# A graph attention layer: one operation over eight slots in place of two over four, in three steps of each tile

### What does this kernel compute?

```python
h = jnp.maximum(_layernorm(x, axis=-1), 0.0)
w_m = (efeat @ W_msg + b_msg).reshape(E, 16, 16)
w_a = (efeat @ W_attn + b_attn).reshape(E, 16, 16)
h_src = h[src][:, :, None]
e1 = w_m * h_src                                   # messages
e2 = w_a * h_src                                   # logits
seg_max = jax.ops.segment_max(e2, dst, num_segments=N)
ex = jnp.exp(e2 - seg_max[dst])
denom = jax.ops.segment_sum(ex, dst, num_segments=N)
attn = ex / denom[dst]
x = x + jax.ops.segment_sum(e1 * attn, dst, num_segments=N).sum(axis=1)
```

### What was edited?

The two halves of the differences and of the weighting on VectorE and of the exponentials on ScalarE become one operation over all slots of the tile (seven in the groups of nodes). The counts of the semaphores `diff`, `exp_made` and `weighted` fall from two to one per tile. The order of the functions on each engine stays.

```diff
             def sum_slots(t, j):
                 if j == 0:
-                    pe.wait_ge(S("weighted"), 2 * t + 2)
+                    pe.wait_ge(S("weighted"), t + 1)
...
             def sum_group(b):
                 t = TILES + b
-                pe.wait_ge(S("weighted"), 2 * t + 2)
+                pe.wait_ge(S("weighted"), t + 1)
...
             def exps(t):
-                for h in range(2):
-                    act.wait_ge(S("diff"), 2 * t + h + 1)
-                    logits = logits_of(t)[:, max(4 * h, 0 if t < TILES else 1):4 * h + 4]
-                    a.activation(logits, logits, ACT.Exp).then_inc(S("exp_made"), 1)
+                act.wait_ge(S("diff"), t + 1)
+                logits = logits_of(t)[:, 0 if t < TILES else 1:]
+                a.activation(logits, logits, ACT.Exp).then_inc(S("exp_made"), 1)
...
-                for h in range(2):
-                    lo, hi = max(4 * h, slots.start), 4 * h + 4
-                    half = logits_of(t)[:, lo:hi]
-                    v.tensor_tensor(half, half, by_slot(t, lo, hi), ALU.subtract).then_inc(S("diff"), 1)
+                logits = logits[:, slots]
+                v.tensor_tensor(logits, logits, by_slot(t, slots.start, SLOTS), ALU.subtract).then_inc(S("diff"), 1)
 
             def weight(t, slots):
-                for h in range(2):
-                    lo, hi = max(4 * h, slots.start), 4 * h + 4
-                    dve.wait_ge(S("exp_made"), 2 * t + h + 1)
-                    half = messages_of(t)[:, lo:hi]
-                    v.tensor_tensor(half, half, logits_of(t)[:, lo:hi], ALU.mult).then_inc(S("weighted"), 1)
+                dve.wait_ge(S("exp_made"), t + 1)
+                sent = messages_of(t)[:, slots]
+                v.tensor_tensor(sent, sent, logits_of(t)[:, slots], ALU.mult).then_inc(S("weighted"), 1)
```

### What did one profiled run look like?

One profiled execution on the slowest core, in us unless ns is written; L12 is line 12 of the kernel. 1 busy time (PEld: TensorE's weight loads), 2 busy tenths in 40 slices (PEclk: granted clock), 3 DMA queues, 4 the chain that ended last, 5 costly groups with the idle time before them and its releaser, 6 DMA issues.

```text
span 6227.9 us, 79202 instructions
## 1 busy us (share of the span) xinstructions
PE 4099.9 (66%) x24589; PEld 2748.5 (44%) x24589; DVE 4948.9 (79%) x7870; ACT 2436.9 (39%) x3724; POOL 2107.3 (34%) x1922
## 2 busy tenths in 40 slices
PE   2633333336776888888888855549998999766665
PEld 1422222223334333333333322228887888755555
DVE  8577777774433999999999988988884777499998
ACT  1167777782111233323333221226664666411111
POOL 3677777720001555555555545620000000000000
PEclk6555555557885888888888877779997999755555
DMA  1111111120000111111111111126552222133332
GB/s 40 29 47 29 27 28 27 30 71 2 1 1 12 45 47 47 43 47 47 47 46 44 46 28 27 27 79 176 177 179 76 90 90 92 57 127 129 134 128 95
DMA packets 202993, 391.54 MB, mean 63 GB/s; under 512 B 72643, under 2 KB 117334, under 8 KB 202095
## 3 DMA queue, kind: packets, MB, share of 16 engines
q1 hardware_dynamic: 140895, 364.98, 18.2%
q0 software_dynamic: 61712, 21.50, 2.9%
HBM read 267.74 MB, written 125.06 MB: 63 GB/s over the span
## 4 chain that ended last, share of the span: by engine, by line
PE 39%; DVE 27%; issue 18%; POOL 12%; ACT 3%; DMA 1%; DVEq 0%; SPq 0%; ACTq 0%; POOLq 0%
POOL sorted_d L658 12%; PE ps L1057 10%; PE ps L1027 8%; DVE arena L1725 5%; PE ps L857 5%; PE ps L917 4%; PE ps L1094 3%; PE ps L1003 3%; DVE arena L1747 2%; DVE arena L1736 2%; DVE arena L1597 2%; DVE arena L1754 2%; PE ps L790 1%; DVE arena L1763 1%; DVE arena L1737 1%
## 5 line engine op out<-in xcount | busy, mean ns | idle before, releaser
L668 POOL DMA_INDIRECT arena<-h_tab,arena x808 | 888.8, 1100 | 1364.4 <-DMA h_tab<-nodes 682.4
L917 PE MATMUL ps<-arena,ident 128*128 128x512 f32 x1616 | 910.9, 713 | 108.4 <-DVE arena L1754 108.4
L658 POOL DMA_INDIRECT sorted_d<-arena x808 | 861.1, 1066 | 303.3 <-issue 255.4
L1307 ACT CAST arena<-arena 128x2560 f32<-128x2560 bf16 x150 | 725.5, 4837 | 420.9 <-DVE arena L1866 420.9
L1057 PE MATMUL ps<-arena 128*128 128x128 f32 x6000 | 785.0, 288 | 9.2 <-issue 1.6
L1027 PE MATMUL ps<-arena 128*128 x6000 | 550.1, 205 | 290.7 <-issue 232.5
L1057 PEld LDWEIGHTS ps<-arena 128*128 128x128 f32 x6000 | 730.5, 200 | 23.8 <-issue 13.8
L1597 DVE TENSOR_TENSOR arena<-arena,ps 128x128 f32 x1500 | 429.1, 286 | 246.3 <-PE ps L828 81.0
L1027 PEld LDWEIGHTS ps<-arena 128*128 128x128 bf16 x6000 | 431.5, 105 | 422.8 <-issue 332.2
L1725 DVE TENSOR_TENSOR arena<-ps,arena 128x1024 f32<-128x1024 f32 (+1 forms) x504 | 574.1, 1187 | 32.1 <-PE ps L898 16.7
L828 PE MATMUL ps<-arena 128*128 128x128 bf16 x1500 | 229.0, 308 | 504.2 <-DVE arena L1576 441.7
(11 more groups left out here) (378 smaller groups left out, 6616.1 us busy)
## 6 DMA issues: line engine op xcount, KB each, us to landing
arena<-rows_d SPq DMA_DIRECT2D x150, 640.0 KB, 5.1
arena<-onehots_d SPq DMA_DIRECT2D x150, 640.0 KB, 3.9
onehots_d<-arena SPq DMA_DIRECT2D x75, 640.0 KB
comb_d<-arena SPq DMA_DIRECT2D x101, 384.0 KB, 2.8
feat_d<-nodes SPq DMA_DIRECT2D x101, 200.0 KB
arena<-feat_d SPq DMA_DIRECT2D x101, 200.0 KB
arena<-h_tab,arena POOLq DMA_INDIRECT x983, 2.7
sorted_d<-arena POOLq DMA_INDIRECT x808
```

The source lines that it names most:

```text
L658: g.indirect_dma_start(sorted_d, bass.IndirectOffsetOnAxis(idx[:, c:c + 1], axis=0), rec[:, s, t, :], None).then_inc(S(f"scattered{t % 2}" ...
L668: g.indirect_dma_start(hsrc[:, t % 3, s, :], None, h_tab[0], bass.IndirectOffsetOnAxis(from_i[:, c:c + 1], axis=0)).then_inc(S(f"hsrc_in{t ...
L917: mm = pe.matmul(ps[:, 4, :], ident[:, :], terms[:, t % 2, slot, :], start=slot == 0, stop=slot == SLOTS - 1)
L1307: a.copy(ohe[:, n % 2, :, :], ohe_b[:, n % 2, :, :].rearrange("p e c -> p c e")).then_inc(S("ohe_widened"), 1)
```

### What were the times without the change?

| what | value |
|---|---|
| median of the runs | 6228.81 us |
| the profiled execution's own time | 6229.83 us |
| its span | 6227.9 us |
| granted TensorE clock, mean | 0.719 |
| VectorE (DVE) busy, whole span | 4948.9 us (79%) |
| TensorE (PE) busy, whole span | 4099.9 us (66%) |
| ScalarE (ACT) busy, whole span | 2436.9 us (39%) |
| DVE, PE and ACT busy in the 100 us from 3000 | 97.42, 81.05 and 30.04 us |
| first and last weighting (L1754) start at | 2007.2 and 4133.9 us |

### Faster or slower?

The edit hardly moved the run time (+0.21%).

The kernel after takes 6243.46 us, the median of 13 runs (6238.85 to 6245.73), against 6229.15 us for the kernel before in 13 runs beside them (6227.06 to 6234.7). The ratio is 1.0021, with a 95% interval of 1.0012 to 1.0029: slower by 0.2%, some 14 us. The profiled execution took 6239.15 us, its span is 6237.3 us.

What follows compares the result with a forecast made beforehand. VectorE was taken to set the pace in the attention layer (busy 97.42 of 100 us). From 6228.8 us, +12 for 101 tiles and -2 for 25 groups gave about 6239 us, range 6225 to 6256.

Steps and rivals of the forecast that it cites:

- The direction: Whole kernel: slightly slower, 6228.8 to about 6239 us, within 0.2% (0.50); slower by over 0.2% 0.42, faster 0.08.
- the mechanism: Attention tiles: exponentials no longer start under the second difference, so VectorE newly waits before the weighting with nothing to fill it.
- The loss per tile: 101 attention tiles: the weighting starts 0.19 us later and ends 0.12 us later, about +12 us in all.
- The gain of the merges on VectorE: Attention tiles: one 2048-element operation lasts about 2.3 us; differences end about 0.12 us earlier, weighting shortens by about 0.07 us.
- The start of the weighting: Attention tiles: a 1.97 us exponential ends at about 4.3 us; the weighting starts at about 4.32 us, previously 4.13.
- The 25 groups of nodes: Groups of nodes: merge and group_features cover the exponential; one shorter weighting each saves about 0.07 us, some -2 us.
- The rival: Attention tiles: exponential takes 2.1 us or VectorE saves nothing; 0.25 us lost each, about 6252 us; slower by over 0.2%: 0.42.
- the second way: Attention tiles, within the rival: VectorE's long operations save nothing of their overlapped starts; each tile loses 0.25 us, about 6252 us.

### Why was the prediction right on the whole, and which of its steps missed?

The forecast was 6239 us, within 0.2% of before, with 6225 to 6256 as the range. Measured were 6243.46 us, about 14 us (ratio 1.0021) above the kernel before. That lies on the line between two outcomes of the forecast, within 0.2% (0.50) and slower by more (0.42), and the interval of the ratio, 1.0012 to 1.0029, covers both. The direction and the mechanism were right. The loss per tile was put too low, a gain through TensorE's clock was not seen, and a third, small term brought nothing.

**The main cause.** In the attention layer VectorE sets the pace, and the exponential on ScalarE now stands between two operations of VectorE with too little beside it. Before, its first half ran under the second difference. After the change it begins when the whole difference is done and must end before the weighting begins: it ends 4.32 us after the differences start, while the running maximum, the only work in between, is through at 3.97. VectorE stands idle 0.45 us in a usual tile, 47.1 us over 101 tiles. With the same long operations of VectorE but half of the exponential left out, the wait was gone and the kernel took 6197.76 us, 46 us less. With the exponentials alone made one operation and VectorE's in halves, it took 6278.69 us. With the differences alone made one it took 6205.66 us, faster than the 6229.15 us before. With the whole change but two exponentials of the old size it took 6259.02 us, so it is not the single operation on ScalarE that costs: the single weighting must wait for the whole exponential, in one piece or in two. So the merges on VectorE gain, and the exposed exponential takes more than they bring.

**The gain of the merges on VectorE: right in the tiles.** Forecast were 0.12 us less for the difference and 0.07 for the weighting. From start to start the difference took 2.20 us instead of 2.34, and the weighting 2.21 instead of 2.28. The Trainium skill, Perfetto Trace Analysis, "Optimizing Scalar/DVE Operations", says that grouping into larger operations can improve throughput where the engine is saturated, and gives about 60 ns of overhead per operation of VectorE in SBUF; the 70 to 140 ns of this trace are at and above it. The same section says that breaking up instructions may let work finish sooner where such an engine isn't saturated but makes others idle. That is this ScalarE, busy 28 of 100 us. The runs with the exponentials alone whole (slower) and with the differences alone whole (faster) agree with it; the run with two exponentials and one weighting, 6259.02 us, shows that the split helps in this chain only where the operation behind it is split too.

**The start of the weighting: mis-sized.** The forecast put it at 4.32 us after the start of the differences, as the end of a 1.97 us exponential and almost nothing behind it. The exponential took 2.00 us and ended at 4.32, but the weighting began at 4.42, 0.10 us after ScalarE's record ends. That step was put at about 0.02. Of the 0.10 us the hand-over itself is 0.03, as the first tile shows; the other 0.07 go with a separate wait instruction (21 ns long) that stands ahead of the weighting in all later tiles. The forecast also took run_max to be through at about 4.05 us; it was through at 3.97, which changed nothing, as the exponential ends last. A usual tile therefore loses 0.23 us (15.96 against 15.73), and not 0.12; over 99 tiles that is +22.8 us instead of +12. The first tile, which has no running maximum to cover the exponential, waits 1.98 us for it, and adds 2.1 us that the forecast didn't have.

**TensorE's clock: not in the forecast.** Of the tiles before, 62 of 99 were some 0.33 us longer than the others, because TensorE was at its 1.2 GHz level when it made the weights of a tile (granted clock 0.50 in all 62, 0.65 or more in the 37 others) and VectorE waited 0.23 us for them. After, it was 27 of 99, and the mean granted clock in the middle of the layer rose from 0.83 to 0.90. That gave back about 35 x 0.33 = 11.5 us and hid the error above. So the closeness of 6239 to 6243 is in part luck: +22.8 + 2.1 - 11.5 = +13.4 us, against +13.8 from the first to the last tile start in the trace. Why the longer tiles become fewer is not settled. Their number does not follow the length of a tile: 15 at 15.61 us, 17 at 15.54, 62 at 15.73, 27 at 15.96, 47 at 16.04, 60 at 16.16. The four kernels with the difference in one operation have the fewer (15, 17, 27, 47) and the two with it in halves the more (62, 60); no run shows why.

**The 25 groups of nodes: a term that brought nothing.** Forecast was -2 us from their shorter weighting. From the first to the last of their final sums went 484.1 us before and 483.9 after. That the work in between hides the exponential there was right. What failed is that VectorE sets the pace there too: in each group it waits for TensorE's sum of the slots. VectorE's busy time fell by 3.0 us over the groups, and its wait for that sum rose by 3.1 us, from 35.9 to 39.0. The shorter weighting did let TensorE begin the sum 0.06 us earlier behind it, but the sum lasted 7.81 us instead of 7.75; why is not shown.

**The rival.** The forecast's way to clearly slower was a loss of 0.25 us per tile, from a longer exponential or from VectorE saving nothing. The loss in a usual tile was nearly that large, 0.23 us, but by neither way: the exponential took 2.00 us, near the forecast 1.97, and VectorE saved its part. By the forecast's own terms the second way would also cost more than 0.25 us: 0.12 for the net loss, 0.12 for the difference and 0.07 for the weighting make 0.31.

### What carries over to other kernels?

Before two halves of a chain that passes between two engines are made one operation, look at what the second half hides: an engine busy 30% of the time still sets the pace once nothing runs beside it. Here it is enough to merge the step ahead of the hand-over (the whole difference, the exponentials and the weighting left in halves: 6205.66 us) and leave halves where the next engine can begin on the first while the other makes the second. That works here because the first half of the exponential is done before VectorE is through with the running maximum, about 3.4 against 4.0 us. And count, in such a sum, the hand-over itself, any separate wait instruction, and the tiles in which another engine was the last to be ready, since their number may change with the order of arrival.

### What did the runs show of the hardware beyond what was expected?

The hand-over between VectorE and ScalarE took about 0.03 us in either direction: ScalarE began 0.03 us after the end of VectorE's difference (3000.22 + 2.29 to 3002.54), and in the first tile VectorE's weighting began 0.03 us after the end of the exponential (2007.23 + 1.91 to 2009.18; 0.033 us before rounding). In the other tiles it was 0.10 us (3002.54 + 2.00 to 3004.64), and there a wait instruction of its own stands ahead of the weighting. Over the whole kernel after, VectorE started about 0.10 us behind the ScalarE operation it had waited for in 224 places with such an instruction in between and in none without, and about 0.03 us behind it in 28 places without one and in one with.

Two exponentials of 1024 elements that are both ready last 2.06 us together, against 2.00 us for one of 2048: on ScalarE there was almost nothing to gain from the merge.

GpSimd's gathers lengthened with VectorE's operations. Their mean rose from 1100 ns to 1428 ns with all three merges, and was 1236 ns with the differences alone whole. It is not the length alone that counts: with only the exponentials merged it was 1152 ns. The single gathers of the kernel after show what a gather met. One that began under the difference of 2.29 us, one that began under the weighting of 2.29 us, and one that began under a product of VectorE, which takes one of its inputs from PSUM:

```profile
3001.37 1.96 POOL L668 DMA_INDIRECT arena<-h_tab,arena  x1 [0.30 <-issue]
...
3004.89 2.87 POOL L668 DMA_INDIRECT arena<-h_tab,arena  x1 [0.31 <-issue]
...
3009.50 0.95 POOL L668 DMA_INDIRECT arena<-h_tab,arena  x1 [0.30 <-issue]
```

The first two end 0.82 us after VectorE's operation does. So do, within a few ns on the mean, all 96 that began under a weighting (mean 2.86 us), all 96 under a difference (1.95 us) and all 96 under the first maximum (1.80 us), three operations with both inputs in SBUF. The 203 that began under a product lasted 0.95 us, and none over 0.96.

The Trainium skill, SBUF — State Buffer, "SBUF: two separate sides", describes a port pair that VectorE and GpSimd share as an exclusive lock, taken for a whole instruction, also by an operation of VectorE with two SBUF inputs where the GpSimd operation reads SBUF. These rows agree with it: the gather has an SBUF tile (`arena`) among its inputs, and only the operations with two SBUF inputs held it.

VectorE's operations moved by far less. In the kernel before, a gather began about 0.02 us after the second half of the difference in 98 of the 101 tiles, and in 97 of them that half lasted 1.27 to 1.28 us, where the first half lasts 1.23 and the halves of the weighting 1.22. The single difference was not lengthened in this way, so some 0.05 of the 0.14 us that it saves may come from there; no run isolates that.

The longer gathers cost nothing in time: from 2010 to 3620 us VectorE waits for no gather in either kernel, and GpSimd's own waiting for VectorE fell from 464.8 us to 214.6 us, so the gathers only used up slack.
